# The feed-forward part of a banded-attention stage, spread over six units of 128 tokens in place of four

## The chip, the cores and the metric

The kernel is one program on one core of a Trainium2 chip. Its time is the device time of one execution in microseconds (us); lower is better. The engines are TensorE (PE; PEld is its weight load), VectorE (DVE), ScalarE (ACT), GpSimd (POOL) and SyncE (SP, which here only issues DMAs). Each runs its own instructions in program order, and they hand work to each other by semaphores: `wait_ge(sem, n)` holds an engine's queue until the semaphore has counted to n.

## What is computed

The program is two blocks of two layers each: a state-space scan, a two-layer transformer with local attention, a second state-space layer, and a routed feed-forward layer, with layer norms between them. The change touches only the transformer, which the kernel calls stage 1. For 8 sequences of 512 tokens of width 128, and for each of two layers l:

```python
h = shift_token(x)                      # second half of the channels one token late
q, k, v = jnp.split(h @ wqkv[l], 3, axis=-1)            # 8 heads of 64
q, k = rotary_xpos(l2norm(q) * q_scale[l], l2norm(k) * k_scale[l])
o = local_attention(q, k, v)            # window 64 and the one before, softmax
x = x + o @ wo[l]
h = shift_token(x)
h = (h - mean(h)) / sqrt(var(h) + 1e-5) * ln_g[l] + ln_b[l]
a, g = jnp.split(h @ w1[l] + b1[l], 2, axis=-1)
x = x + (a * gelu(g)) @ w2[l] + b2[l]
```

The inner width of the feed-forward part is 341, padded to three chunks of 128.

## The kernel before

Stage 1 (`stage1`) works on turns and units. A turn n is one layer of one sequence (16 turns: 8 sequences of layer 0, then 8 of layer 1); a unit k is one tile of 128 tokens of a turn (4 to a turn, 64 in all), and j = k mod 4 is its place in the turn. Each engine has one loop over k, written out by hand, in which the work on several units is interleaved: in pass k of the loop, PE transposes the probabilities of unit k (L808) and the output of unit k-1 (L802), makes the scores of unit k+1 (mask L783, products L791), multiplies the probabilities of unit k with the values (`outputs`, L840), transposes q and k of unit k+2 (L825) and projects unit k+3 (L773). ACT copies the transposed probabilities (L945), takes inverse norms (L929, L931), copies the transposed output (L962), computes exponentials (L938), copies q and k (L953, L955), and squares (L924). DVE takes the row maxima (L1092) and their scaled negatives (L1094), normalises the output (L1102, L1103), rotates q and k (L1067 to L1069), copies v (L1086), sums squares (L1075) and clips them (L1080). POOL adds the rotated halves (L1022, L1025) and scales k (L1031).

The feed-forward part of a turn follows its attention, in passes of the next turn and the one after. Its steps, in their order, and their place before the change (j is that of the pass; "front" is ahead of the scores, or on ACT and DVE ahead of the exponentials and row maxima; "end" is behind the unit's other work):

- project_out (PE L848) and its addition to z (DVE L1108): end of j=0. It is followed by three DMAs on SP that shift the tokens (`shift_tokens`, L741 to L743).
- statistics (DVE L1114 to L1117), then the root (POOL L1036): end of j=1.
- norm (DVE L1124), transpose_normed (PE L857), scale_normed (ACT L975): front of j=2.
- three chunks of w1 (`up_chunk`, PE L869), each read out by gate_chunk (ACT L981) and value_chunk (DVE L1132) before the next, since they share two PSUM banks (VALUE and GATE) with the transposes of q and k: chunk 0 at the end of j=2, chunk 1 at the front of j=3, chunk 2 at its end.
- gelu (ACT L985): end of j=3. The function needs another activation table, so a table load stands on either side of it.
- apply_gates (DVE L1137), between the row maxima and the rotation, then down (PE L882, in bank GATE) and its addition to z (DVE L1108): j=0 of the turn after.
- add_b2 (POOL L1040): j=1.

At j=1, front, PE also transposes z of the next turn (L759) and ACT copies it (L968, L970). PSUM bank psF serves the transposes of outputs and of z and project_out in turn.

Of the kernel before, what the change touches and what calls it, by code (L numbers as in the profile page):

```python
# [664 lines left out]
def stage1(nc, z, con, w):  # L665
# [8 lines left out]
    with ExitStack() as ctx:  # L674
# [78 lines left out]
        def _(pe):  # L753
# [57 lines left out]
            def transpose_qk(k):  # L811
# [3 lines left out]
                if j == 1 and is_turn(n - 2):  # L815
                    pe.wait_ge(S.z_ffn, n - 1)
                if j == 2 and is_turn(n - 1):
                    pe.wait_ge(S.fnT, n)
                if j == 3 and is_turn(n - 1):
                    chunk_taken(n - 1, 1)  # L820
# [7 lines left out]
            def outputs(k):  # L828
# [3 lines left out]
                ahead = min(k + 3, UNITS)  # L832
                for r in range(2):
                    pe.wait_ge(PT[r], k + 1)
                    for sem in ((S.rot_q, S.sq_q), (S.rot_k, S.sq_k))[r]:
                        pe.wait_ge(sem, ahead)
                    for p in range(PAIRS):
                        for half in range(2):
                            q = half * WINDOW
                            last = pe.matmul(psA[q:q + WINDOW, r, p * DV:(p + 1) * DV], probT[:, r, p, q:q + WINDOW],  # L840
                                             (v_skew, v)[half][:, j, 2 * p + r, :], start=True, stop=True, skip_group_check=True)
                    last.then_inc(av[r], 1)
# [9 lines left out]
            def transpose_normed(n):  # L852
                pe.wait_ge(S.fn, n + 1)
                pe.wait_ge(S.qT, min((n + 1) * TILES + 4, UNITS))
# [5 lines left out]
            def up_chunk(n, c):  # L860
                pe.wait_ge(S.fnT, n + 1)
                ahead = min((n + 1) * TILES + (5, 5, 6)[c], UNITS)
                pe.wait_ge(S.qT, ahead)
                pe.wait_ge(S.kT, ahead)
                if c:
                    chunk_taken(n, c - 1)
                for g in range(2):
# [8 lines left out]
            def down(n):  # L876
                pe.wait_ge(S.hid, n + 1)
                pe.wait_ge(S.kT, min((n + 2) * TILES + 3, UNITS))
# [7 lines left out]
            for k in range(-AHEAD, UNITS + 2 * TILES):  # L886
# [4 lines left out]
                if is_unit(k - 1):  # L891
                    transpose_output(k - 1)
                if j == 1 and is_turn(n + 1):
                    transpose_z(n + 1)
                if j == 2 and is_turn(n - 1):
                    transpose_normed(n - 1)
                if j == 3 and is_turn(n - 1):
                    up_chunk(n - 1, 1)
                if is_unit(k + 1):
                    scores(k + 1)  # L900
                if is_unit(k):
                    outputs(k)
                if is_unit(k + 2):
                    transpose_qk(k + 2)
                if is_unit(k + 3):
                    project(k + 3)
# [1221 lines left out]
```

## Time and profile before

| | |
|---|---|
| median of 3 runs | 2156.57 us (2156.45 to 2159.44) |
| profiled execution | 2161.68 us |
| its span, first to last instruction | 2159.9 us |
| mean granted TensorE clock | 0.798 |
| busy over the span | PE 69%, DVE 57%, ACT 46%, POOL 33% |

Stage 1 is the stretch from about 375 to 1450 us of the span. A row of the timeline is: start in us from the span's start, duration in us, engine, line, operation, what is written and read, shapes, how many instructions in a row; in brackets the idle time of that engine just before it and what ended it. A wait is put down to the semaphore that came last. The granted clock is the share of TensorE's full clock that it was given: 1.00 is 2.4 GHz, 0.50 is 1.2 GHz.

### The profile page before, as it was taken

How to read it: one execution, taken by the hardware profiler on the slowest of the kernel's cores; microseconds unless marked ns; L12 is line 12 of the kernel's file. 1: busy time of each engine (PE TensorE's matmuls, PEld its weight loads, DVE VectorE, ACT ScalarE, POOL GpSimd, SP SyncE). 2: the span in 40 equal slices, each digit the busy share in tenths (PEclk: the TensorE clock that was granted, in tenths of full speed). 3: DMA queues.
4: the chain of work that ended last, by engine and by line, in shares of the span. 5: the costliest groups of instructions: out<-in, count | busy, mean ns of one | idle time of the engine just before them, and what ended most of it. 6: DMA issues, size and time to landing. Idle time of an engine off the chain costs nothing. (4 is left out here: it accounts for less than half of the span.)

```text
span 2159.9 us, 31197 instructions
## 1 busy us (share of the span) xinstructions
PE 1490.3 (69%) x9867; PEld 948.5 (44%) x9931; DVE 1236.9 (57%) x3171; ACT 986.8 (46%) x2106; POOL 719.6 (33%) x738
## 2 busy tenths in 40 slices
PE   3477882777877777877777877631888888844485
PEld 1244441454544555544555544520344433323475
DVE  5788875675565655565655565417555555552364
ACT  5555544555555555555555555415322223232352
POOL 1577773332222222222222222103221222235465
PEclk9577765898988888988989988865877777755697
DMA  1000002010001010001010001015000000001320
GB/s 45 1 1 1 1 1 81 21 28 19 16 19 23 18 23 19 15 19 23 19 22 20 15 19 23 11 35 178 5 10 6 5 0 0 0 1 42 95 65 16
DMA packets 44999, 51.74 MB, mean 24 GB/s; under 512 B 21025, under 2 KB 32163, under 8 KB 44722
## 3 DMA queue, kind: packets, MB, share of 16 engines
q1 hardware_dynamic: 42066, 43.53, 7.7%
q0 software_dynamic: 2784, 6.35, 0.9%
q8 instruction: 78, 1.28, 0.2%
q14 instruction: 71, 0.58, 0.1%
HBM read 17.15 MB, written 11.97 MB: 13 GB/s over the span
## 5 line engine op out<-in xcount | busy, mean ns | idle before, releaser
L938 ACT ACTIVATE a_prob<-a_psS,a_nmax,a_rc 128x128 f32<-128x128 f32 x512 | 192.3, 456 | 178.0 <-DVE a_nmax L1094 177.5
L1022 POOL TENSOR_TENSOR a_qr<-a_cq,a_sq_rot 128x512 f32<-128x512 f32 x64 | 81.3, 1271 | 466.4 <-DVE a_sq_rot L1069 466.4
L1092 DVE TENSOR_REDUCE a_mraw<-a_psS 128x4 f32<-128x512 f32 x128 | 87.8, 686 | 226.3 <-PE a_psS L791 225.9
L773 PE MATMUL a_psA<-s_wqkv,a_hT 128*128 128x512 f32 x384 | 185.5, 620 | 9.1 <-issue 1.5
L1031 POOL TENSOR_TENSOR a_krn<-a_ck,a_rc 128x512 f32<-128x512 f32 x64 | 66.7, 1042 | 163.5 <-issue 145.0
L869 PE MATMUL a_psT<-a_fnT,s_up 128*128 128x512 f32 x192 | 97.3, 630 | 31.2 <-DVE a_hid L1132 14.8
L1470 POOL TENSOR_TENSOR s_Cdec<-s_dec,s_xc 64x512 f32<-64x512 f32 x32 | 42.7, 1335 | 224.1 <-ACT s_dec L1438 224.1
L427 POOL TENSOR_TENSOR s_root<-s_ss,con_sb 128x4 f32<-128x4 f32 x104 | 104.7, 1007 | 32.3 <-DVE s_ss L384 28.6
L520 PE MATMUL s_psY<-s_hC,con_sb 128*128 128x320 f32 x208 | 111.8, 646 | 0.0
L945 ACT COPY a_probT<-a_psS 128x512 f32<-128x512 f32 x128 | 69.5, 606 | 86.2 <-PE a_psS L808 86.0
L857 PE MATMUL a_psT<-con_sb,a_fn 128*128 128x128 f32 x64 | 17.9, 435 | 130.7 <-DVE a_fn L1124 130.7
L773 PEld LDWEIGHTS a_psA<-s_wqkv,a_hT 128*128 128x128 f32 x384 | 69.8, 195 | 86.5 <-issue 84.5
L1025 POOL TENSOR_TENSOR a_ck<-a_ck,a_sk_rot 128x512 f32<-128x512 f32 x64 | 81.5, 1273 | 79.0 <-DVE a_sk_rot L1069 79.0
L791 PE MATMUL a_psS<-a_kT,a_qT 64*64 64x128 f32 x2048 | 96.8, 344 | 0.0
L434 POOL TENSOR_TENSOR s_hC<-s_Cs,s_h 128x320 f32<-128x320 f32 x104 | 85.1, 821 | 32.6 <-DVE s_sq L379 31.7
L1434 ACT ACTIVATE s_E<-s_psE 128x512 f32<-128x512 f32 x32 | 19.0, 593 | 168.1 <-PE s_psE L1367 168.1
L414 DVE TENSOR_TENSOR_SCAN s_h<-s_dA,s_dBx 128x352 f32<-128x352 f32 x104 | 93.2, 896 | 3.8 <-DVE s_dBx L409 0.2
L474 ACT COPY s_Cs<-s_psC 128x320 f32<-128x320 f32 x104 | 44.2, 425 | 107.1 <-POOL s_hC L434 93.8
L791 PEld LDWEIGHTS a_psS<-a_kT,a_qT 64*64 64x64 f32 x2048 | 76.7, 174 | 33.0 <-issue 33.0
L840 PE MATMUL a_psA<-a_v_skew,a_probT 128*64 128x65 f32 x1024 | 91.0, 255 | 0.0
L840 PE MATMUL a_psA<-a_v,a_probT 128*64 128x65 f32 x1024 | 91.0, 255 | 0.0
L502 PE MATMUL s_psS<-s_sq,w_norm_ones 128*128 128x36 f32 x208 | 53.2, 348 | 52.7 <-DVE s_sq L379 52.4
(277 smaller groups left out, 4060.5 us busy)
## 6 DMA issues: line engine op xcount, KB each, us to landing
a_v_skew<-a_v SPq DMA_DIRECT2D x112, 130.0 KB, 2.4
by_expert<-s_pad SPq DMA_DIRECT2D x1, 5050.5 KB, 27.3
e_blk<-by_expert SPq DMA_DIRECT2D x39, 129.5 KB, 2.1
s_wts<-ew SPq DMA_DIRECT2D x8, 515.0 KB, 8.5
a_ft<-y_tok SPq DMA_DIRECT2D x16, 128.0 KB
s_xin<-xn_tok SPq DMA_DIRECT2D x8, 256.0 KB, 2.3
a_ft<-y_tok SPq DMA_DIRECT2D x16, 127.0 KB
s_wqkv<-wqkv SPq DMA_DIRECT2D x1, 1536.0 KB, 8.3
```

What stands on the lines that cost most here:

```text
L414: step(dve, dve.tensor_tensor_scan(half(h[:, q, c, :], i), half(dA[:, c, :], i), half(dBx[:, q, c, :], i), 0.0, ALU.mult, ALU.add), S.h, m ...
L427: pool.tensor_tensor(root[:, i, :], ss[:, i, :], con["mhalf"][:, 0:HALF_B], ALU.pow).then_inc(S.root, 1)
L434: pool.tensor_tensor(by_chunk(hC[:, n, :]), by_chunk(Cs[:, n, :]), state_of(h[:, g % 2, :, :], n, 0), ALU.mult).then_inc(S.hC, 1)
L520: pe.matmul(psY[:, g % 2, 0:GW], con["ident"], hC[:, n, :], start=False, stop=n == N - 1).then_inc(S.Y, 1)
L773: pe.matmul(psA[:, i, :], h, w["wqkv"][:, layer(n), i, :], start=True, stop=True).then_inc(sem, 1)
L791: last = pe.matmul(psS[q:q + WINDOW, r, p * P:(p + 1) * P], qT[f, p, q:q + WINDOW], kT[f, p, keys], start=False, stop=True, skip_group_che ...
L840: last = pe.matmul(psA[q:q + WINDOW, r, p * DV:(p + 1) * DV], probT[:, r, p, q:q + WINDOW], (v_skew, v)[half][:, j, 2 * p + r, :], start=T ...
L869: last = pe.matmul(psT[:, g, :], up_of(n)[:, first:first + P], fnT[:, :], start=True, stop=True)
L938: last = act.activation(prob[:, r, p, :], psS[:, r, p * P:(p + 1) * P], ACT.Exp, bias=nmax[:, r, p:p + 1], scale=rc[:, k % 4, h:h + 1])
L1022: pool.tensor_tensor(qr[:, :], cq[:, :], sq_rot[:, :], ALU.add).then_inc(S.qr, 1)
L1025: pool.tensor_tensor(ck[:, :], ck[:, :], sk_rot[:, :], ALU.add).then_inc(S.kr, 1)
L1092: step(dve, dve.tensor_reduce(mraw[:, r, :], psS[:, r, :].rearrange("p (h c) -> p h c", h=PAIRS), AX.X, ALU.max, negate=True), S.mraw, 2 * ...
```

## The change

On PE, ACT, DVE and POOL the steps of the feed-forward part are put into other passes; no operation is added or removed. The places are now:

- project_out and its addition: end of j=0 as before, now with nothing of an earlier turn's `down` ahead of it; the DMAs of SP are unchanged.
- statistics: end of j=1 as before.
- norm: j=2, no longer at the front but between the row maxima and the rotation; transpose_normed and scale_normed: end of j=2.
- chunk 0: front of j=3; chunk 1: end of j=3; chunk 2: front of j=0 of the turn after.
- gelu: end of that j=0.
- apply_gates, down and the addition: j=1 of the turn after, the addition behind the statistics of the turn that follows; add_b2: j=2.

With them go the waits that guard the shared banks. On ACT copy_output now comes ahead of the inverse norms in every pass, and ACT's loop runs four passes longer. `outputs` takes its half r as an argument and is called for both in the order it had.

```diff
--- before.py
+++ after.py
@@ -812,12 +812,10 @@
                 n, j = divmod(k - 2, TILES)
                 if j == 0 and is_turn(n - 2):
                     chunk_taken(n - 2, 2)
-                if j == 1 and is_turn(n - 2):
+                if j == 2 and is_turn(n - 2):
                     pe.wait_ge(S.z_ffn, n - 1)
-                if j == 2 and is_turn(n - 1):
-                    pe.wait_ge(S.fnT, n)
                 if j == 3 and is_turn(n - 1):
-                    chunk_taken(n - 1, 1)
+                    chunk_taken(n - 1, 0)
                 for bank, src, made, taken, sem in ((0, qr, S.qr, S.qT, S.qt), (1, krn, S.krn, S.kT, S.kt)):
                     pe.wait_ge(made, k + 1)
                     at_least(pe, taken, k)
@@ -825,21 +823,19 @@
                         last = pe.transpose(psT[:, bank, p * P:(p + 1) * P], src[:, p * P:(p + 1) * P], con["ident"])
                     last.then_inc(sem, 1)
 
-            def outputs(k):
+            def outputs(k, r):
                 n, j = divmod(k, TILES)
                 pe.wait_ge(S.v, k + 1)
                 pe.wait_ge(skew[j], (n + 1) * (32 if j else 16))
-                ahead = min(k + 3, UNITS)
-                for r in range(2):
-                    pe.wait_ge(PT[r], k + 1)
-                    for sem in ((S.rot_q, S.sq_q), (S.rot_k, S.sq_k))[r]:
-                        pe.wait_ge(sem, ahead)
-                    for p in range(PAIRS):
-                        for half in range(2):
-                            q = half * WINDOW
-                            last = pe.matmul(psA[q:q + WINDOW, r, p * DV:(p + 1) * DV], probT[:, r, p, q:q + WINDOW],
-                                             (v_skew, v)[half][:, j, 2 * p + r, :], start=True, stop=True, skip_group_check=True)
-                    last.then_inc(av[r], 1)
+                pe.wait_ge(PT[r], k + 1)
+                for sem in ((S.rot_q, S.sq_q), (S.rot_k, S.sq_k))[r]:
+                    pe.wait_ge(sem, min(k + 3, UNITS))
+                for p in range(PAIRS):
+                    for half in range(2):
+                        q = half * WINDOW
+                        last = pe.matmul(psA[q:q + WINDOW, r, p * DV:(p + 1) * DV], probT[:, r, p, q:q + WINDOW],
+                                         (v_skew, v)[half][:, j, 2 * p + r, :], start=True, stop=True, skip_group_check=True)
+                last.then_inc(av[r], 1)
 
             def project_out(n):
                 pe.wait_ge(S.oT, (n + 1) * TILES)
@@ -851,7 +847,7 @@
 
             def transpose_normed(n):
                 pe.wait_ge(S.fn, n + 1)
-                pe.wait_ge(S.qT, min((n + 1) * TILES + 4, UNITS))
+                pe.wait_ge(S.qT, min((n + 1) * TILES + 5, UNITS))
                 at_least(pe, S.value, n * KH)
                 for j in range(TILES):
                     last = pe.transpose(VALUE[:, j * P:(j + 1) * P], fn[:, j, :], con["ident"])
@@ -859,11 +855,13 @@
 
             def up_chunk(n, c):
                 pe.wait_ge(S.fnT, n + 1)
-                ahead = min((n + 1) * TILES + (5, 5, 6)[c], UNITS)
+                ahead = min((n + 1) * TILES + (5, 6, 6)[c], UNITS)
                 pe.wait_ge(S.qT, ahead)
                 pe.wait_ge(S.kT, ahead)
                 if c:
                     chunk_taken(n, c - 1)
+                else:
+                    at_least(pe, S.z_ffn, n)
                 for g in range(2):
                     first = (g * KH + c) * P
                     last = pe.matmul(psT[:, g, :], up_of(n)[:, first:first + P], fnT[:, :], start=True, stop=True)
@@ -875,7 +873,7 @@
 
             def down(n):
                 pe.wait_ge(S.hid, n + 1)
-                pe.wait_ge(S.kT, min((n + 2) * TILES + 3, UNITS))
+                pe.wait_ge(S.kT, min((n + 2) * TILES + 4, UNITS))
                 pe.wait_ge(S.gate, (n + 1) * KH)
                 for j in range(TILES):
                     for c in range(KH):
@@ -890,28 +888,29 @@
                     transpose_probabilities(k, 1)
                 if is_unit(k - 1):
                     transpose_output(k - 1)
+                if j == 0 and is_turn(n - 2):
+                    up_chunk(n - 2, 2)
                 if j == 1 and is_turn(n + 1):
                     transpose_z(n + 1)
+                if j == 3 and is_turn(n - 1):
+                    up_chunk(n - 1, 0)
+                if is_unit(k + 1):
+                    scores(k + 1)
+                if is_unit(k):
+                    outputs(k, 0)
+                    outputs(k, 1)
+                if is_unit(k + 2):
+                    transpose_qk(k + 2)
+                if is_unit(k + 3):
+                    project(k + 3)
+                if j == 0 and is_turn(n - 1):
+                    project_out(n - 1)
+                if j == 1 and is_turn(n - 2):
+                    down(n - 2)
                 if j == 2 and is_turn(n - 1):
                     transpose_normed(n - 1)
                 if j == 3 and is_turn(n - 1):
                     up_chunk(n - 1, 1)
-                if is_unit(k + 1):
-                    scores(k + 1)
-                if is_unit(k):
-                    outputs(k)
-                if is_unit(k + 2):
-                    transpose_qk(k + 2)
-                if is_unit(k + 3):
-                    project(k + 3)
-                if j == 0 and is_turn(n - 2):
-                    down(n - 2)
-                if j == 0 and is_turn(n - 1):
-                    project_out(n - 1)
-                if j == 2 and is_turn(n - 1):
-                    up_chunk(n - 1, 0)
-                if j == 3 and is_turn(n - 1):
-                    up_chunk(n - 1, 2)
 
         @block.scalar
         def _(act):
@@ -986,21 +985,21 @@
                 load_ln_exp(nc, act)
 
             load_ln_exp(nc, act)
-            for k in range(-AHEAD, UNITS + TILES):
+            for k in range(-AHEAD, UNITS + 2 * TILES):
                 n, j = divmod(k, TILES)
                 if is_unit(k):
                     copy_probabilities(k, 0)
                     copy_probabilities(k, 1)
+                if is_unit(k - 1):
+                    copy_output(k - 1)
                 if is_unit(k + 2):
                     inverse_norms(k + 2)
-                if is_unit(k - 1):
-                    copy_output(k - 1)
+                if j == 0 and is_turn(n - 2):
+                    gate_chunk(n - 2, 2)
                 if j == 1 and is_turn(n + 1):
                     copy_z(n + 1)
-                if j == 2 and is_turn(n - 1):
-                    scale_normed(n - 1)
                 if j == 3 and is_turn(n - 1):
-                    gate_chunk(n - 1, 1)
+                    gate_chunk(n - 1, 0)
                 if is_unit(k + 1):
                     exponentials(k + 1, 0)
                     exponentials(k + 1, 1)
@@ -1008,11 +1007,12 @@
                     copy_qk(k + 2)
                 if is_unit(k + 3):
                     squares(k + 3)
+                if j == 0 and is_turn(n - 2):
+                    gelu(n - 2)
                 if j == 2 and is_turn(n - 1):
-                    gate_chunk(n - 1, 0)
+                    scale_normed(n - 1)
                 if j == 3 and is_turn(n - 1):
-                    gate_chunk(n - 1, 2)
-                    gelu(n - 1)
+                    gate_chunk(n - 1, 1)
 
         @block.gpsimd
         def _(pool):
@@ -1043,7 +1043,7 @@
                 n, j = divmod(k, TILES)
                 if is_unit(k + 2):
                     scale_k(k + 2)
-                if j == 1 and is_turn(n - 2):
+                if j == 2 and is_turn(n - 2):
                     add_b2(n - 2)
                 if is_unit(k + 3):
                     combine(k + 3)
@@ -1139,18 +1139,20 @@
             dve.wait_ge(w["S"].tab, LAYERS)
             for k in range(-AHEAD, UNITS + 2 * TILES):
                 n, j = divmod(k, TILES)
-                if j == 2 and is_turn(n - 1):
-                    norm(n - 1)
+                if j == 0 and is_turn(n - 2):
+                    value_chunk(n - 2, 2)
                 if j == 3 and is_turn(n - 1):
-                    value_chunk(n - 1, 1)
+                    value_chunk(n - 1, 0)
                 if is_unit(k + 1):
                     row_max(k + 1, 0)
                 if is_unit(k):
                     normalise_output(k)
                 if is_unit(k + 1):
                     row_max(k + 1, 1)
-                if j == 0 and is_turn(n - 2):
+                if j == 1 and is_turn(n - 2):
                     apply_gates(n - 2)
+                if j == 2 and is_turn(n - 1):
+                    norm(n - 1)
                 if is_unit(k + 3):
                     rotate(k + 3, 0)
                     copy_v(k + 3)
@@ -1158,16 +1160,14 @@
                     sum_squares(k + 3, 1)
                     sum_squares(k + 3, 0)
                     clip(k + 3)
-                if j == 0 and is_turn(n - 2):
-                    add_to_z(n - 2, GATE, S.down, S.z_ffn)
                 if j == 0 and is_turn(n - 1):
                     add_to_z(n - 1, psF[:, 0, :], S.wo, S.z_att)
                 if j == 1 and is_turn(n - 1):
                     statistics(n - 1)
-                if j == 2 and is_turn(n - 1):
-                    value_chunk(n - 1, 0)
+                if j == 1 and is_turn(n - 2):
+                    add_to_z(n - 2, GATE, S.down, S.z_ffn)
                 if j == 3 and is_turn(n - 1):
-                    value_chunk(n - 1, 2)
+                    value_chunk(n - 1, 1)
 
 
 def layout1(a, np):
```

## Rows read from the trace of the kernel before

**Rows 1.** Windows: stretch, its us, busy PE PEld DVE ACT POOL (count), PEclk, DMA.

```profile
506.70:1349.96 843.26, 628.19 (x5722) 435.30 (x5776) 488.95 (x1105) 459.66 (x1001) 215.35 (x182) 0.88 0.09 20
960.99:978.41 17.42, 15.75 (x155) 12.74 (x158) 9.95 (x19) 8.10 (x19) 4.81 (x4) 0.95 0.05 11
978.41:996.24 17.83, 9.89 (x97) 6.89 (x100) 11.04 (x32) 7.60 (x18) 4.57 (x4) 0.82 0.13 30
996.24:1009.60 13.36, 11.82 (x103) 6.99 (x106) 8.69 (x18) 8.09 (x19) 3.58 (x3) 0.98 0.10 21
1009.60:1025.67 16.07, 10.72 (x97) 6.78 (x100) 7.93 (x17) 11.57 (x21) 3.58 (x3) 0.84 0.08 18
427.37:436.52 9.15, 7.83 (x95) 5.32 (x98) 7.83 (x16) 6.81 (x18) 3.60 (x3) 1.00 0.14 31
```

**Rows 2.** Waits in the stretch from 506.7 to 1350 us: total, times, longest.

```profile
PE a_psT L857 <- DVE a_fn L1124: 98.8, 13, 7.6
...
PE a_psS L783 <- ACT a_probT L945: 60.5, 13, 4.7
```

**Rows 3.** Timeline of DVE, one steady turn.

```profile
964.57 1.76 DVE L1137 TENSOR_TENSOR a_hid<-a_hid,a_gl 128x1536 f32<-128x1536 f32 x1
966.24 0.69 DVE L1067 TENSOR_TENSOR a_cq<-a_psA,s_rot_tab 128x512 f32<-128x512 f32 x1
...
970.75 0.68 DVE L1108 TENSOR_TENSOR y_tok<-y_tok,a_psT 128x512 f32<-128x512 f32 x1
...
978.41 0.69 DVE L1092 TENSOR_REDUCE a_mraw<-a_psS 128x4 f32<-128x512 f32 x1 [3.94 <-PE a_psS L791]
...
981.11 0.16 DVE L1094 TENSOR_TENSOR a_nmax<-a_mraw,a_rc 128x4 f32<-128x4 f32 x1
...
987.02 0.86 DVE L1114 BATCH_NORM_STATS2 a_fstats<-a_ft 128x6 f32<-128x128 f32 x4
...
989.12 0.17 DVE L1117 TENSOR_SCALAR a_frstd<-a_frstd 128x4 f32<-128x4 f32 x1
990.41 1.83 DVE L1124 TENSOR_SCALAR a_fn<-a_ft,a_fmean,a_frstd 128x128 f32<-128x128 f32 x4 [1.13 <-POOL a_frstd L1036]
```

**Rows 4.** Timeline of ACT, the same turn.

```profile
983.15 0.62 ACT L955 COPY a_kT<-a_psT 128x512 f32<-128x512 f32 x1
983.64 1.12 ACT L924 ACTIVATE a_sq<-a_psA 128x512 f32<-128x512 f32 x2
...
993.46 0.78 ACT L975 ACTIVATE a_fnT<-a_psT,s_up 128x512 f32<-128x512 f32 x1 [5.38 <-PE a_psT L857]
...
1017.87 1.28 ACT L985 ACT_TABLE_LOAD   x1
1019.17 1.48 ACT L985 ACTIVATE a_gl<-a_gl 128x1536 f32<-128x1536 f32 x1
...
1021.96 1.07 ACT L945 COPY a_probT<-a_psS 128x512 f32<-128x512 f32 x2
...
1023.30 0.57 ACT L962 COPY a_oT<-a_psF 128x512 f32<-128x512 f32 x1
```

**Rows 5.** Timeline of PE, the same turn.

```profile
970.01 3.74 PE L848 MATMUL a_psF<-s_wo,a_oT 128*128 128x128 f32 x32
...
976.27 0.63 PE L759 MATMUL a_psF<-con_sb,y_tok 128*128 128x128 f32 x4 [0.91 <-ACT a_oT L962]
...
977.26 1.10 PE L791 MATMUL a_psS<-a_kT,a_qT 64*64 64x128 f32 x32
...
1002.03 1.96 PE L869 MATMUL a_psT<-a_fnT,s_up 128*128 128x512 f32 x4 [0.53 <-ACT a_kT L955]
...
1006.13 1.96 PE L869 MATMUL a_psT<-a_fnT,s_up 128*128 128x512 f32 x4 [0.84 <-DVE a_hid L1132]
...
1023.63 1.99 PE L791 MATMUL a_psS<-a_kT,a_qT 64*64 64x128 f32 x32
```

**Rows 6.** Timeline of DVE behind the last unit.

```profile
1418.96 0.87 DVE L1114 BATCH_NORM_STATS2 a_fstats<-a_ft 128x6 f32<-128x128 f32 x4 [11.05 <-DMA a_ft<-y_tok]
```

## Prediction

> **What bounds the kernel now.** I read the windows first. Call interval j the stretch from the first row maximum that DVE takes in the pass of place j to the one in the next pass. 13 steady turns take 843.26 us, 64.87 each [rows 1]. One of them, from 960.99 on, splits into 17.42, 17.83, 13.36 and 16.07 us, while a unit without any feed-forward work takes 9.15 [rows 1]. So 4 x 9.15 = 36.6 us of a turn are attention and 28.3 are what the feed-forward part adds. PE is busy 48.2 of 64.87 us and DVE 37.6 (628.19/13 and 488.95/13), so neither is full: the turn is a chain that runs from engine to engine. The waits say where. PE stands 7.6 us once a turn until DVE has normed the tokens, and 4.7 us once until ACT has copied the probabilities [rows 2]. The timelines show the reasons. In interval 1, statistics (987.02 to 989.29), POOL's root, norm (990.41, 1.83 us), transpose and scaling (993.46, 0.78) follow each other, all of them ahead of the next scores in the queues [rows 3, 4]. In interval 3, ACT finishes the gate chunk, loads a table, does gelu, and loads the table back, 1017.87 to 1021.96, with the copy of the probabilities behind it [rows 4]. After both stops the granted clock is 0.5 for a while: the scores at 1023.63 take 1.99 us [rows 5], and intervals 1 and 3 have a mean clock of 0.82 and 0.84 where the plain unit has 1.00 [rows 1]. In interval 0, PE has down and project_out (3.74 us, [rows 5]) one behind the other.
>
> **The change, interval by interval.** I lay the new order over the timeline of the unit that starts at 978.41, which runs undisturbed at full clock up to its statistics [rows 3]; times are from its first row maximum. Its marks: second maximum scaled at 2.86; copy of k ends at 5.36; squares end at 6.35 [rows 3, 4]. PE's projection ends at about 5.0.
>
> Interval 0 (now: chunk 2 read out before it begins, project_out, gelu). ACT runs gelu right behind the squares, without the gate chunk that stood between: 6.35 + 4.09 (1017.87 to 1021.96) = 10.45. The two copies of probabilities take 1.07, the copy of the output, now ahead of the inverse norms, 0.57 more: 12.0 [rows 4]. The transposes of z wait for that copy and start at 12.15; from their start (976.27) to the row maximum (978.41) are 2.14 [rows 3, 5]. Interval: 14.3, before 17.42. PE meanwhile does project_out (5 to 8.6), the transposes of the probabilities, and those of the output, which wait for the addition to z: done at about 10.3. So gelu lies beside project_out, and ACT decides by 1.8 us.
>
> Interval 1 (apply_gates, statistics, down, its addition). DVE's queue: 2.86, apply_gates 1.76 (from 2.78 to 4.54), rotation to clip 4.51 (966.24 to 970.75): 9.0. Statistics to the end of L1117 2.27: 11.2. Addition 0.68: 11.9 [rows 3]. The next row maximum stands behind it, and this is a wait that the change adds for all that follows: row maxima, exponentials, PE. PE itself would be ready: down, not in these rows but about 2.8 at full clock (24 of project_out's 32 matmuls, which take 3.74, [rows 5]), starts behind the copy of k at 5.4 and the next scores are there at about 11.4. So DVE decides: 11.9, before 17.83. POOL's root (about 1.0, the idle time between L1117 and norm, 1.13, less its hand-overs) and then scale_k end at about 1.5 of the next interval, when PE wants that k.
>
> Interval 2 (norm behind the row maxima, transpose and scaling at the end, chunk 0 at the next front). The outputs are long done when it begins, which brings the second maximum forward by 0.2. Norm costs DVE 1.83 at most and rotation has 0.4 of idle time ahead of it; DVE is not last. Squares end at about 6.1, scaling 0.78: 6.9. Chunk 0 on PE 1.96: 9.0, and from the end of a chunk to the row maximum are 1.51 (1008.09 to 1009.60): 10.5 [rows 1, 4, 5]. Before: 13.36.
>
> Interval 3 (chunk 1 at the end, chunk 2 at the front). This is the old interval 2 with its number of chunks. From the end of the copy of k (just before 1002.03, where PE waited for it) to 1009.60 are 7.7 [rows 1, 5]; 5.36 + 7.7 = 13.1. Before: 16.07.
>
> New turn: 14.3 + 11.9 + 10.5 + 13.1 = 49.8, 15.1 less. The floor that supports it: four plain units at 9.15 already contain 7.83 of PE work each, and project_out, down, three chunks, and the transposes of z and of the normed tokens add about 3.7 + 2.8 + 5.9 + 1.3 = 13.7, so PE needs some 45 us [rows 1, 5].
>
> The waits that move with the banks (chunk taken, z_ffn, qT and kT counts) cost nothing: each producer ends in an earlier interval, the nearest being the readout of chunk 2 at about 12.4 of interval 3, 0.7 ahead of its end. If that cover went, the q transposes would slip by the difference. add_b2 on POOL moves behind scale_k of the next pass and delays only a sum that DVE makes ready later. SP's queue is not touched.
>
> **The clock.** PE stands still for 7.6 and 4.7 us now and the clock falls after both; pauses of 0.9 (976.27) are passed at mean clock 0.95 or more [rows 1, 2, 5]. The new interval 0 leaves a pause of 1.8 us, between these. If the clock falls there, z transposes and scores take up to twice as long (scores 1.99 in place of 1.10, so some 1 to 1.8 us with the rest) and the outputs after them delay interval 1 by about 0.9: 2.3 a turn. I take half of it, 1.1, since the pause is nearer to 0.9 than to 4.7, and keep 0 and 2.3 for the range.
>
> **The sum**, against the profiled execution. 13 turns x 15.07 = 196. The first turn with a feed-forward part has no down yet, so its interval 0 gains nothing: 12. The last turn has intervals 0 and 1: (17.42 + 17.83) - (14.3 + 11.9) = 9. Behind the last unit, gelu and apply_gates of the turn before leave the way to project_out, 4.1 + 1.8 = 6, and the chain from there on stays as it is. Clock: -14. Together 209, so 2161.7 - 209 = 1952.7 by its own time. The profiled execution is 5.1 over the median of the runs: **1948**.
>
> **A rule weighed against this.** The Trainium skill (ScalarE: Activation LUTs, What ACT_TABLE_LOAD costs) has a switch of tables at about 2.66 us, the load plus a drain of 1.38. The rows have 1.28 for the load and gelu starts 0.02 later [rows 4]; the measurement decides. By the page the gelu block would be some 2.7 longer, on the path of interval 0: an estimate of 36 us more over the turns.
>
> **The rivals.**
> (a) The clock falls in every turn in interval 0, and the pauses of interval 3 add to it. For it: the pause is twice as long as any that was passed. 13 x 1.2 more: 1964, and up to 1975 if interval 2 suffers too. Chance 0.2.
> (b) Statistics has to wait for the shifted tokens. Behind the last unit, DVE stood 11.05 us from its addition to z to the landing [rows 6]. The new order adds at about 9.4 of interval 0 and wants the tokens at 9.0 of interval 1, 13.9 later: 2.8 us in hand. Every us of landing above 13.9 holds DVE and all behind it, 13 us in all; were it 18, 2000. Against: no statistics in the steady turns waits today, at 12.5. Chance 0.08.
> (c) Slower than before: the denser schedule makes many short pauses instead of two long ones, and TensorE is kept at 1.2 GHz through them. The price: the scores show 1.99 at that clock against 1.10 at full [rows 5], and at such ratios I estimate a turn's 45 us of PE work at some 85. The turn is 49.8 + 35f for a share f at 1.2 GHz, and passes 64.87 at f = 0.43; at 0.6 it is 71, and the kernel takes 2240. Against: the plain unit has pauses of 1.3 us in 9.15 (9.15 - 7.83) and a clock of 1.00 [rows 1]. Chance 0.02. By the Trainium skill (TensorE: Matmul & The Clock Gate, A second HAM failure mode) such micro-idles between groups of matmuls do make the clock go up and down; by the row of the plain unit they do not here.
> (d) The change does not hide what it moves: DVE or POOL is slower beside the other (norm 1.83 beside POOL's scale_k), hand-overs that I count as hidden come to 2 us more in each interval: 1948 + 14 x 7 = 2046 at most, 2000 as its middle. Chance 0.1.
>
> **How the numbers follow.** Forecast as worked out, within 1920 and 1962: 0.6. Its low end is no clock loss (1934) and another us off each turn, since my hand-overs are rounded up. (a) 0.2, (b) 0.08, (d) 0.1, (c) 0.02. The range reaches through (a) and the nearer half of (b) and (d), to 1990: 1918 to 1990. A measurement of this kernel can tell 0.2%, about 4 us, from no change. Only (c) is slower; with 0.01 for what I have not seen, slower 0.03, within 0.2% 0.01, faster 0.96.
>
> **What would show it.** Row maxima 14.3, 11.9, 10.5 and 13.1 us apart; both waits of [rows 2] gone from PE, and in their place one of about 2 us for the output's copy at the transposes of z; in interval 1 the row maximum right behind DVE's addition, with no idle time; gelu beside project_out; mean clock of the turns from 0.88 to about 0.97. Wrong would be: idle time on DVE before statistics (b), a clock under 0.9 (a, c), intervals 0 and 1 that add up to more than 30 (d).

## The result, and the profile after

| | before | after |
|---|---|---|
| median | 2156.57 us | 1950.7 us (1945.26 to 1952.12, 3 runs) |
| profiled execution | 2161.68 us | 1945.26 us |
| span, granted clock | 2159.9 us, 0.798 | 1943.5 us, 0.834 |
| busy PE, DVE, ACT, POOL | 69, 57, 46, 33% | 75, 63, 51, 37% |

The ratio is 0.9035, 95% interval 0.9006 to 0.9065: 206 us less; 1948 was forecast. First the windows of the kernel after, same columns as [rows 1]: the 13 steady turns, four intervals of one turn, and one interval 0 in which the clock fell.

```profile
492.30:1157.60 665.30, 599.78 (x5774) 405.12 (x5776) 483.33 (x1105) 457.53 (x1001) 215.66 (x182) 0.98 0.11 25
...
850.73:865.05 14.32, 12.09 (x132) 9.36 (x133) 7.87 (x17) 12.06 (x22) 3.59 (x3) 1.00 0.06 14
865.05:876.79 11.74, 11.12 (x128) 8.28 (x130) 11.11 (x29) 6.95 (x17) 2.98 (x3) 1.00 0.20 43
876.79:887.76 10.97, 10.24 (x98) 6.10 (x96) 9.52 (x22) 8.08 (x19) 6.43 (x6) 1.00 0.12 26
887.76:900.85 13.09, 11.61 (x104) 6.72 (x106) 8.70 (x19) 8.11 (x19) 3.59 (x3) 1.00 0.10 22
900.85:916.50 15.65, 13.43 (x130) 10.12 (x132) 7.87 (x18) 12.05 (x22) 3.59 (x3) 0.90 0.06 14
```

A turn takes 51.2 us (665.30/13) in place of 64.87, with the same instructions on DVE, ACT and POOL (the counts of the first row are those of [rows 1]) and nearly the same busy time there (DVE 483 us, before 489). PE's busy time fell from 628 to 600 us; its mean granted clock in these turns is 0.98, before 0.88. Of the waits in that stretch the two stops of [rows 2] are gone, and PE's longest is now this one, 25.1 us in total:

```profile
PE a_psF L759 <- ACT a_oT L961: 25.1, 13, 2.0
```

The timeline of ACT in interval 0 of that turn answers to [rows 4]: gelu directly behind the squares, then the copies.

```profile
855.96 1.13 ACT L923 ACTIVATE a_sq<-a_psA 128x512 f32<-128x512 f32 x2
857.11 1.28 ACT L984 ACT_TABLE_LOAD   x1
858.40 1.49 ACT L984 ACTIVATE a_gl<-a_gl 128x1536 f32<-128x1536 f32 x1
...
861.20 1.07 ACT L944 COPY a_probT<-a_psS 128x512 f32<-128x512 f32 x2
862.16 0.61 ACT L961 COPY a_oT<-a_psF 128x512 f32<-128x512 f32 x1
```

PE beside it answers to [rows 5]: project_out is done before gelu is, and the pause is in front of the z transposes.

```profile
855.56 3.73 PE L844 MATMUL a_psF<-s_wo,a_oT 128*128 128x128 f32 x32
...
860.29 0.63 PE L802 MATMUL a_psF<-con_sb,a_o 128*128 128x128 f32 x4
862.91 0.63 PE L759 MATMUL a_psF<-con_sb,y_tok 128*128 128x128 f32 x4 [1.99 <-ACT a_oT L961]
```

And DVE at the end of interval 1: no idle time between the statistics, the addition and the next row maximum.

```profile
876.12 0.17 DVE L1117 TENSOR_SCALAR a_frstd<-a_frstd 128x4 f32<-128x4 f32 x1
876.20 0.68 DVE L1108 TENSOR_TENSOR y_tok<-y_tok,a_psT 128x512 f32<-128x512 f32 x1
876.79 0.68 DVE L1092 TENSOR_REDUCE a_mraw<-a_psS 128x4 f32<-128x512 f32 x1
877.51 0.91 DVE L1094 TENSOR_TENSOR a_nmax<-a_mraw,a_rc 128x4 f32<-128x4 f32 x1
```

### The profile page after: what moved, and what is told of

Same layout as the page of the kernel before. It is cut to its first block and busy times, and to the rows that moved or that the text cites. A ratio compares the mean times of both kernels' runs of the same rounds, so it can differ in the third digit from the quotient of the medians.

```text
span 1943.5 us, 31340 instructions
## 1 busy us (share of the span) xinstructions
PE 1452.8 (75%) x9931; PEld 910.3 (47%) x9931; DVE 1230.2 (63%) x3171; ACT 984.5 (51%) x2106; POOL 720.2 (37%) x738
## 5 line engine op out<-in xcount | busy, mean ns | idle before, releaser
L867 PE MATMUL a_psT<-a_fnT,s_up 128*128 128x512 f32 x192 | 95.9, 623 | 24.6 <-DVE a_hid L1132 13.1
L1031 POOL TENSOR_TENSOR a_krn<-a_ck,a_rc 128x512 f32<-128x512 f32 x64 | 66.7, 1043 | 92.2 <-issue 78.1
L502 PEld LDWEIGHTS s_psS<-s_sq,w_norm_ones 128*128 128x128 f32 x208 | 43.8, 258 | 91.1 <-DVE s_sq L379 88.5
L1504 DVE SCALAR_TENSOR_TENSOR s_acc<-s_craw,s_small,s_acc 64x512 f32<-64x512 f32 (+1 forms) x96 | 82.7, 862 | 3.4
L1075 DVE TENSOR_REDUCE a_ss<-a_sq 128x8 f32<-128x512 f32 x128 | 81.2, 676 | 0.0
L791 PE MATMUL a_psS<-a_kT,a_qT 64*64 64x128 f32 x2048 | 77.9, 295 | 0.0
L923 ACT ACTIVATE a_sq<-a_psA 128x512 f32<-128x512 f32 x128 | 73.4, 632 | 8.9 <-PE a_psA L773 8.6
```

The source lines that it names most:

```text
L502: pe.matmul(psS[:, i, 0:(N + 1) * HALF_B], w["norm_ones"], flat(sq[:, i, :, :]), start=True, stop=True).then_inc(S.ones, 1)
L867: last = pe.matmul(psT[:, g, :], up_of(n)[:, first:first + P], fnT[:, :], start=True, stop=True)
L1504: ins = dve.scalar_tensor_tensor(out=acc[r, g, :], in0=craw[r, g, TAPS - 1 - t:TAPS - 1 - t + SEQ], scalar=cw[r, g, TAPS - 1 - t:TAPS - t] ...
```

## The experiments

All times are medians beside the kernel before on the same chip, or one execution where no interval is given. "Stage" is from the first row maximum to the end of the last add_b2 in the profile, read the same way in each: 1056.3 us before, 847.8 after. The code behind stage 1 is the same in all runs and took from 700.5 to 713.5 us, so of a single execution the stage and its intervals say more than the whole time. Edits are shown in their main lines.

**a_again**: the changed kernel unaltered, on one chip with a_fill, a_zlate and a_both.

> The changed kernel as it is, on the chip of the three kernels beside it, to compare them with. 1951, interval 0 at 14.3 in the turns where the clock holds and 15.5 to 16.1 where it falls; intervals 1 to 3 at 11.7, 11.0 and 13.1.

1952.24 us (6 runs), ratio 0.9046 [0.9024, 0.9069]; stage 847.7. Its profiled execution spans 1951.2 us, 7.7 more than the first one. The difference lies behind stage 1 (710.4 against 700.5 us there, 710.2 before), in code that the change doesn't touch. So the stage gained 208.5 us, and the 216 us between the two profiled executions contain some 8 that aren't the change's.

**b_order**: one part alone, in the kernel before.

```diff
+                if is_unit(k - 1):
+                    copy_output(k - 1)
                 if is_unit(k + 2):
                     inverse_norms(k + 2)
-                if is_unit(k - 1):
-                    copy_output(k - 1)
```

> The kernel before with one part of the change alone: ACT copies the transposed output ahead of the inverse norms. By the chain theory (each interval ends with the last of its waits, as laid out in the prediction) the z transposes of interval 0 wait for that copy and it comes only some 0.2 us earlier there, because the output's transpose ends at about the same time as ACT's inverse norms: 13 x 0.2 = 3 us. The prediction priced this part at nothing outside interval 0; but the very first interval of the stage went from 14.2 to 10.5 us with the change, and there the copy stood behind inverse norms that waited for DVE's clip, so I expect the same 3.6 to 4.5 us here. Together 2149 to 2152. By the rival (the first interval became shorter because the clock happened to hold) nothing: 2156.

2155.68, ratio 0.9995 [0.9982, 1.0008]: by the time of the runs no difference that can be told, which is the rival's number and not the 2149 to 2152 expected. In the profile the stage is 6.3 us shorter (1050.0). Most of that is the stage's first interval 0, 10.56 us in place of 14.19, and this repeats: it is 14.19 in the kernel before and in b_down and b_norm, which keep the old order, and 10.6 or less in every run with the new one. So the part is real and small, and this is where the prediction, which priced it at nothing, missed some 4 us.

**b_down**: the last part alone (apply_gates, down and its addition from j=0 to j=1, add_b2 to j=2).

```diff
-                if j == 0 and is_turn(n - 2):
-                    down(n - 2)
                 if j == 0 and is_turn(n - 1):
                     project_out(n - 1)
+                if j == 1 and is_turn(n - 2):
+                    down(n - 2)
...
-                if j == 0 and is_turn(n - 2):
+                if j == 1 and is_turn(n - 2):
                     apply_gates(n - 2)
```

> The kernel before with the last part of the feed-forward work alone moved: apply_gates, down, its addition and add_b2 one pass later (j=1, add_b2 at j=2); norm, chunks and gelu stay. Chain theory: interval 0 loses down (2.9 us on PE between projection and project_out), from 17.4 to about 14.5; interval 1 is still the serial way statistics, root, norm, transpose, scaling, and gets apply_gates' extra 0.35 us on DVE, while the addition fits into the wait for the root: 17.8 to 18.2. Sum of a turn 62.4, 13 turns x 2.5 = 32 us: 2124. Rival (the clock is what costs, and a pass with down in it keeps TensorE busy through the stop of interval 1): interval 1 shrinks too, by 1 us or more, below 2112. Rival (what counts is that the work is spread, each part giving its share of the 206 us): about 2090.

2117.46. Its windows, intervals 0 to 3 of one turn:

```profile
692.10:705.81 13.71, 12.66 (x132) 9.90 (x134) 7.85 (x18) 8.00 (x19) 3.59 (x3) 0.96 0.06 13
705.81:724.55 18.74, 12.62 (x124) 9.29 (x124) 13.99 (x34) 7.73 (x18) 5.81 (x5) 0.91 0.13 28
724.55:737.62 13.07, 11.59 (x104) 6.70 (x104) 8.67 (x19) 8.11 (x19) 3.60 (x3) 1.00 0.10 22
737.62:753.61 15.99, 11.01 (x98) 6.76 (x98) 7.93 (x18) 11.58 (x21) 3.59 (x3) 0.92 0.08 18
```

This is the shortest of the 13 turns, which take 61.5 to 63.6 us and 62.3 on average, where 62.4 was expected. Here interval 0 lost more than down's 2.9 (3.7), and interval 1 grew by 0.9, not by 0.4: the order of the chain theory, with sizes off by up to one us. Interval 1 didn't shrink in any turn (18.7 to 19.1), against the clock rival.

**b_norm**: the first part alone (norm and transpose within j=2, chunk 0 at the front of j=3), with chunks 1 and 2 and gelu left at the end of j=3.

```diff
                 if j == 2 and is_turn(n - 1):
-                    up_chunk(n - 1, 0)
+                    transpose_normed(n - 1)
                 if j == 3 and is_turn(n - 1):
+                    up_chunk(n - 1, 1)
                     up_chunk(n - 1, 2)
```

> The kernel before with the first part alone moved: norm between row maxima and rotation of j=2, transpose and scaling at its end, chunk 0 at the front of j=3, chunks 1 and 2 both at its end, gelu still at the end of j=3, down still at j=0: four units as before. Chain theory: interval 1 falls from 17.8 to about 11.0 (DVE's statistics, then the row maximum), interval 2 to 10.5, but interval 3 grows from 16.1 to about 20, since two chunks and gelu stand one behind the other ahead of the copy of the probabilities, and the clock falls behind that stop; interval 0 stays at 17.4. Turn 59, saved 6 x 13 = 78 us and some 6 in the first and last turn: 2070 to 2080. Rival (the stop of interval 1 was the whole loss, the rest of the change is decoration): interval 3 stays near 16 and the time is near 1990.

2096.3, slower than I expected. Windows of one turn, and ACT in its interval 3:

```profile
682.60:700.01 17.41, 16.22 (x154) 13.29 (x156) 9.95 (x19) 8.12 (x19) 4.82 (x4) 0.91 0.05 10
700.01:710.83 10.82, 9.69 (x128) 6.71 (x128) 9.10 (x27) 6.83 (x17) 2.55 (x2) 1.00 0.22 48
710.83:722.88 12.05, 9.79 (x66) 5.91 (x68) 8.94 (x22) 8.29 (x19) 5.51 (x5) 0.86 0.11 23
722.88:743.87 20.99, 14.74 (x102) 8.52 (x104) 8.68 (x18) 12.27 (x22) 3.69 (x4) 0.83 0.06 14
```

```profile
735.41 0.69 ACT L980 ACTIVATE a_gl<-a_psT,s_up 128x512 f32<-128x512 f32 x1 [4.24 <-PE a_psT L869]
736.12 1.28 ACT L984 ACT_TABLE_LOAD   x1
737.41 1.48 ACT L984 ACTIVATE a_gl<-a_gl 128x1536 f32<-128x1536 f32 x1
738.91 1.28 ACT L219 ACT_TABLE_LOAD   x1
740.20 1.07 ACT L944 COPY a_probT<-a_psS 128x512 f32<-128x512 f32 x2
```

Interval 1 fell to 10.8 as expected, and 4.9 of its 7.0 us came back in interval 3: chunk 1, its readout, chunk 2, its readout and gelu in one row, the copy of the probabilities behind them. Intervals 2 and 3 are each 1 to 1.6 over my estimate, with clocks of 0.86 and 0.83. The two partial kernels take 41 and 62 us off the stage, 103 together; the whole change takes 208.5. So about half of it is left for what neither has, the third chunk and gelu in passes of their own, which is what six units give over four, and for b_order's 6. That half is a difference; no run has both parts together, or the third chunk and gelu alone.

**a_nogelu**: the changed kernel, `ACT.Identity` in place of `ACT.Gelu` and no table loads, so it leaves gelu out of what it computes.

> The changed kernel with the gelu block made short: the same ACT instruction over 1536 columns with the identity in place of gelu, and no table loads; so gelu is left out of what is computed. Chain theory: ACT decided interval 0 by about 2 us; without the two loads (2.6 us) PE's project_out decides, z transposes start at about 11.0 in place of 12.2, and interval 0 is 13.2 in place of 14.3, in all turns, since the pause of TensorE is then under 1 us and the clock holds. Against the mean of 15.3 that is 2.1 x 13 = 27 us, and some 5 in the tail: about 1918. Rival (gelu is wholly hidden beside project_out): interval 0 stays at 14.3, with the clock as before, about 1948.

1915.37. Interval 0 in its second steady turn:

```profile
538.90:551.93 13.03, 12.12 (x130) 9.36 (x132) 7.86 (x17) 9.49 (x20) 3.59 (x3) 1.00 0.06 13
```

13.03 to 13.44 in every turn, clock 1.00, with a pause of 0.7 to 0.8 us in place of 1.9 to 2.0 ahead of the z transposes. So gelu isn't wholly hidden: its table loads hold interval 0 by 1.2 us, and by the clock's fall as well.

**a_fill**: two matmuls more, ahead of the z transposes.

```diff
+                    if is_turn(n - 2):
+                        pe.wait_ge(S.kT, k + 2)
+                        for bank in range(2):
+                            pe.matmul(psT[:, bank, :], up_of(n)[:, 0:P], fnT[:, :], start=True, stop=True)
                     transpose_z(n + 1)
```

> The changed kernel with two more matmuls of 512 columns (0.98 us each at full clock) put on TensorE into the pause of interval 0, ahead of the z transposes; their result is thrown away. If the pause of 1.8 to 2.0 us makes the clock fall (prediction's clock term and rival a), the clock holds in every turn and interval 0 is 14.3 to 14.5 everywhere, against a mean of 15.3: 9 to 12 us less although work is added, about 1940. If something else makes it fall (the chunks, the phase of the program), interval 0 keeps its two lengths and grows by up to 0.3: 1952 to 1956.

1939.25, ratio 0.8985 [0.8956, 0.9015]: 13 us less than a_again, by added work. The same interval in a_fill, then in a_again:

```profile
539.80:554.05 14.25, 13.83 (x134) 10.00 (x136) 7.87 (x17) 12.05 (x22) 3.59 (x3) 1.00 0.06 13
```

```profile
540.20:556.01 15.81, 13.68 (x130) 10.28 (x132) 7.86 (x17) 12.06 (x22) 3.59 (x3) 0.89 0.06 14
```

In a_fill interval 0 takes 14.25 to 14.66 us in all turns, at 1.00; in a_again it takes 15.4 to 15.9 in 8 of the 13. So it is the pause that makes the clock fall, in those turns where it does: with the pause filled it falls in none. Why it held in the other turns, whose pause is as long (1.9 to 2.0 us), no run shows. The Trainium skill (TensorE: Matmul & The Clock Gate, What's actually happening) says that the throttled state is the default and activity releases it; the two rows agree, with 1.00 where the matmuls were added and 0.89 where they were not.

**a_zlate** and **a_both**: better orders. In a_zlate transpose_z comes behind the scores; a_both also reads out chunk 1 ahead of the sums of squares on DVE.

```diff
-                if j == 1 and is_turn(n + 1):
-                    transpose_z(n + 1)
                 if j == 3 and is_turn(n - 1):
                     up_chunk(n - 1, 0)
                 if is_unit(k + 1):
                     scores(k + 1)
+                if j == 1 and is_turn(n + 1):
+                    transpose_z(n + 1)
...
                     rotate(k + 3, 1)
+                if j == 3 and is_turn(n - 1):
+                    value_chunk(n - 1, 1)
+                if is_unit(k + 3):
                     sum_squares(k + 3, 1)
```

> The changed kernel with the z transposes of j=1 moved behind the scores of that pass. Chain theory: the scores no longer wait for the copy of the transposed output and for the z transposes, but for the copies of the probabilities, which end at 11.5; interval 0 goes from 14.3 to 13.1, its pause from 2.0 to 1.3 us, so the clock holds and the mean goes from 15.3 to 13.1. ACT's copy of z then delays the first exponentials by 0.9 us, which interval 1 hides since DVE decides it: 11.7 to 12.0. 13 x 2.2 = 28, less up to 4: 1922 to 1928. Rival (PE decides interval 1 as much as DVE does): interval 1 grows by 0.9 and half of the gain is given back: about 1937.

> a_zlate, and DVE reads out chunk 1 at the end of j=3 ahead of the sums of squares in place of behind the clip. Chain theory: in interval 3 chunk 2 waits for that readout (8.7 + 0.75); ahead of the sums it is done at about 8.4, chunk 2 starts behind the output's transposes at 8.9, and the interval goes from 13.08 to 12.35, 0.7 x 14 = 10 us; together with a_zlate 1912 to 1918. Rival: DVE's sums, clip and the inverse norms, now 0.75 later, hold the next row maximum, and nothing is gained over a_zlate.

1927.58, ratio 0.8937 [0.8908, 0.8967], and 1913.27, ratio 0.8871 [0.8847, 0.8894]. PE in a_zlate:

```profile
548.54 0.79 PE L783 MATMUL a_psS<-s_mask,s_ident 128*128 128x512 bf16 x2 [1.01 <-ACT a_probT L944]
549.26 1.10 PE L791 MATMUL a_psS<-a_kT,a_qT 64*64 64x128 f32 x32
550.29 0.66 PE L759 MATMUL a_psF<-con_sb,y_tok 128*128 128x128 f32 x4
```

The pause is 1.0 us, the clock stays at 1.00, and interval 0 is 13.07. Interval 1 grows to 12.32, more than my 12.0, so about half of the 1.2 us that the order itself gives is given back, and the rest of the gain is the clock. In a_both interval 3 goes from 13.08 to 12.07, more than the 12.35 expected. a_both is 39 us faster than a_again.

**a_dve1** and **a_pe1**: what decides interval 1. One instruction more on DVE (a fill behind the addition, 0.59 us in the trace), or on PE (a matmul behind down).

```diff
                     add_to_z(n - 2, GATE, S.down, S.z_ffn)
+                    dve.memset(idle[:, :], 0.0)
```

```diff
                     down(n - 2)
+                    pe.matmul(VALUE, up_of(n - 2)[:, 0:P], fnT[:, :], start=True, stop=True)
```

> The changed kernel with one more DVE instruction at the end of j=1, a fill of an unused tile of 640 columns behind the addition (0.5 to 0.7 us; the trace will give its length). Chain theory: interval 1 is decided by DVE's queue, so it grows by the whole length of the instruction, 11.74 to about 12.4, in every turn; the other intervals stay. Rival (PE with down in it decides): interval 1 keeps 11.74 and absorbs it.

> The changed kernel with one more matmul of 512 columns (0.98 us at full clock) on TensorE behind down at j=1, its result unused. Chain theory: PE has its scores ready some 0.4 us before DVE takes the row maximum (prediction: 11.4 against 11.9), so interval 1 grows by 0.98 less that, about 0.5 to 0.6: 11.74 to 12.3. Rival (PE decides): it grows by the whole 0.98, to 12.7.

1962.57 and 1955.13; the stages are 851.8 and 851.6 against 847.7, of which 3.0 and 1.7 lie behind the last unit. With the DVE instruction interval 1 is 12.41 as expected, but interval 2 falls from 10.97 to 10.31: the sum, 22.71, is the same. The 13 turns take 664.7 us, in a_again 663.9. With the matmul, 12.32 and 10.58, sum 22.90, 0.2 more. So DVE's queue sets where the mark falls and not the length of the turn. The traces show what holds it: POOL's scale_k, by the same end in both. First the changed kernel, in the turn whose interval 1 begins at 865.05:

```profile
876.37 1.02 POOL L1036 TENSOR_TENSOR a_frstd<-a_frstd,con_sb 128x4 f32<-128x4 f32 x1 [2.29 <-DVE a_frstd L1117]
877.36 1.04 POOL L1031 TENSOR_TENSOR a_krn<-a_ck,a_rc 128x512 f32<-128x512 f32 x1
...
878.45 0.66 PE L823 MATMUL a_psT<-con_sb,a_krn 128*128 128x128 f32 x4 [0.32 <-POOL a_krn L1031]
...
878.45 3.14 ACT L937 ACTIVATE a_prob<-a_psS,a_nmax,a_rc 128x128 f32<-128x128 f32 x8 [2.62 <-DVE a_nmax L1094]
...
881.94 0.61 ACT L954 COPY a_kT<-a_psT 128x512 f32<-128x512 f32 x1
```

Then a_dve1 (DVE and POOL), in a turn whose interval 1 begins at 814.14 and whose clock holds as well:

```profile
827.21 0.29 DVE L1095 TENSOR_TENSOR a_nmax<-a_mraw,a_rc 128x4 f32<-128x4 f32 x1
```

```profile
825.45 1.02 POOL L1037 TENSOR_TENSOR a_frstd<-a_frstd,con_sb 128x4 f32<-128x4 f32 x1 [2.30 <-DVE a_frstd L1118]
826.44 1.04 POOL L1032 TENSOR_TENSOR a_krn<-a_ck,a_rc 128x512 f32<-128x512 f32 x1
```

Statistics, POOL's root, and scale_k behind it end 13.35 and 13.34 us after the beginning of interval 1. Only then do DVE's small product (ended 878.42 and 827.50) and PE's transposes of k go on. The path leads through the product: the exponentials wait for it and ACT then works with a single stop of 0.14 us up to the scaling of the normed tokens (883.38), while the transposes of k are done 2.8 us before ACT gets to their copy. No run moved POOL's own steps; whether root behind scale_k would shorten the turn was not tried.

**a_dma** and **a_dma2**: rival (b), the landing of the shifted tokens. a_dma puts a copy of the third DMA ahead, a_dma2 copies of the first two.

```diff
+                sp.dma_start(spare[:, :, 0:h], z[:, t:t + TILES, 0:h]).then_inc(S.shift, 16)
+                sp.dma_start(spare[1:P, :, h:D], z[0:P - 1, t:t + TILES, h:D]).then_inc(S.shift, 16)
```

> The changed kernel with a fourth DMA on SP ahead of the three that shift the tokens, a copy of the slow one (issued in 7.0 us) into an unused tile, waited for with them. Chain theory and the price of rival (b): statistics needs the tokens 13.9 us after the addition, landing takes 11.05 and now 18, so DVE stands about 4.2 us in interval 1 of each turn whose interval 0 is 14.3 and about 3 in the others: interval 1 at 15 to 16 us, 13 turns x 3.8 = 50 us and 7 each in the first and the last turn, about 2010. The stop also lets the clock fall. Rival (landing overlaps the issue, and the tokens have more time in hand than 2.8 us): interval 1 grows by less than 2 us, under 1980.

> The changed kernel with copies of the first two shift DMAs into an unused tile ahead of the three, waited for with them. In the run with a fourth small DMA the small one was issued in 0.7 us when it stood first, and the last of the three still took 7.0: so that time is the second DMA's transfer (127 KB in pieces of one row, at 15 to 18 GB/s in the windows) and not its own. Doubling the second should put landing at about 11 + 8 = 19 us behind the addition. Price of rival (b): statistics begins 19 - 14 = 5 us late, less 1.5 in turns whose interval 0 is long; interval 1 at 15 to 17 us, the clock falls there, 13 x 4.5 = 58 us and 8 each in the first and the last turn: about 2025. If the tokens have more in hand than 2.8 us, interval 1 shows it directly: its growth is the landing beyond what it had.

a_dma: 1953.3, where about 2010 was expected: no wait in the steady turns. SP shows why my reading of the 7.0 us was wrong:

```profile
857.19 0.69 SPq L742 DMA_DIRECT2D a_spare<-y_tok  x1
...
859.42 7.01 SPq L745 DMA_DIRECT2D a_ft<-y_tok  x1
```

The same small DMA takes 0.69 us to issue when it stands first, and 7.01 behind the others. a_dma2: 2044.56, 92 over a_again, where 73 was expected. In a turn whose interval 0 is undisturbed DVE waits where nothing waited before, and the interval behind it runs at a mean clock of 0.73:

```profile
739.36:756.29 16.93, 11.92 (x148) 8.94 (x148) 11.17 (x29) 6.96 (x17) 2.94 (x3) 1.00 0.20 45
756.29:768.87 12.58, 11.95 (x70) 6.88 (x72) 9.66 (x22) 8.30 (x19) 6.34 (x6) 0.73 0.10 22
```

```profile
753.55 0.87 DVE L1117 BATCH_NORM_STATS2 a_fstats<-a_ft 128x6 f32<-128x128 f32 x4 [5.09 <-DMA a_ft<-y_tok]
```

The mechanism and its price are real, and larger than one for one, since the clock falls behind the wait: for 5.1 us of waiting the turn grows by 6.8 (56.9 against 50.05). The 13 turns hold 69 of the 92 us; 10.5 more lie behind the last unit, where the tokens are waited for in any case. There DVE waits 17.3 us in place of 9.4, so landing is 8.0 later, and of these 5.1 show as a wait in the steady turn: 2.9 us were in hand. In the change itself DVE waits for tokens only in the last turn (2.99 us at 1178.24) and behind the last unit.

## Why the prediction was right, and where it was off

- **The turn.** Forecast 14.3, 11.9, 10.5, 13.1, together 49.8; measured with the clock up 14.3, 11.7, 11.0, 13.1, together 50.0 to 50.1.
- **Interval 0** by ACT's queue, gelu beside project_out, pause of 1.8 us: 1.99 us, ended by the output's copy, as written. a_nogelu shows that ACT decided it.
- **Interval 1**: the length was right, the reason only half. "So DVE decides" fell in a_dve1 as a statement on the turn. The step that failed is the one on POOL: scale_k was put at about 1.5 of the next interval, "when PE wants that k", and costed at nothing. It ends there (1.6), but DVE's product stands until it does, 0.75 us, and the exponentials with it. By the traces that is how interval 2 came out 0.5 us longer than 10.5.
- The prediction took its marks from the unit at 978.41, where scale_k had ended at 976.8 and the product (979.14) took 0.16. The plain unit of [rows 1] already had the hold, 0.82 us:

```profile
428.09 0.82 DVE L1094 TENSOR_TENSOR a_nmax<-a_mraw,a_rc 128x4 f32<-128x4 f32 x1
```

```profile
427.85 1.04 POOL L1031 TENSOR_TENSOR a_krn<-a_ck,a_rc 128x512 f32<-128x512 f32 x1 [0.67 <-POOL a_ck L1025]
```

- **Interval 3** by the old order of two chunks: 13.08 to 13.09.
- **The clock.** I took half of 2.3, that is 1.1 a turn. It fell in interval 0 in 9 of 13 turns, at 1.6 (51.7 against 50.1), which is 1.1 as well. That is luck: a price too high and a frequency too low that cancel. Rival (a) describes most of the turns, at less than its price.
- **Edges.** First turn 11.6 (61.00 to 49.36; forecast 12), last intervals 6.9 (33.03 to 26.15; forecast 9), drain 7.5 (66.7 to 59.2; forecast 6), first units 4.5 (forecast 0, b_order shows it). The new pair of last intervals is the 26.2 forecast, though in two errors that cancel: interval 0 13.1 for 14.3, interval 1 13.1 for 11.9, since the tokens land late. What was missed is the old pair, taken as 35.25 from a steady turn.
- **The total.** With 178.0 for the 13 turns (forecast 196 - 14 = 182) that is 208.5; forecast 209. The half us between them is luck too: the turns and the last intervals gave some 6 less than forecast, the first units and the drain 6 more.
- **The rivals.** (b) did not occur in the steady turns; its margin was there, 2.9 us, and a_dma2 shows what lies beyond. (c) did not occur: the denser turns have a mean clock of 0.98. (d) named DVE or POOL slower beside the other; that is the POOL step, at 0.5 us a turn and not 7.
- **The table switch.** By the figure of the Trainium skill (ScalarE: Activation LUTs, What ACT_TABLE_LOAD costs) interval 0 would have been longer by an estimated 2.7 us; gelu started 0.01 us behind the load (857.11 + 1.28, 858.40), and the trace decides against it once more.

## What to carry to other kernels

When no engine is full and the time is a chain from engine to engine, lay each moved step over an undisturbed unit of the old timeline, engine by engine, and take the last to arrive: four intervals came out within 0.5 us that way. Then look whether two engines that did not overlap in that unit will overlap in the new order, as POOL and DVE did here. Moving one half of such a chain can pile the other half up (b_norm); judge the parts together. A pause of 2 us on TensorE cost its own length and, in 8 or 9 of 13 turns, 1.6 us more in clock, while pauses of 1.0 us (a_zlate) cost none: fill the pause or reorder around it.

## What was not expected

- DVE's product of 128x4 elements, 0.16 us elsewhere, took 0.91 us in each of the 13 turns of the changed kernel and 0.29 in those of a_dve1, and ended each time 0.02 us behind POOL's scale_k: it stood until POOL's instruction was done. Its inputs are two SBUF tiles. Beside POOL's instructions in the changed kernel the row maxima, which read PSUM, took the same 0.68 to 0.69 us as alone, and the product for the output (L1103, one input in PSUM) the same 0.69. The Trainium skill (GPSIMD Engine Reference, Specifications) says that GpSimd's SBUF interfaces are shared with VectorE, with contention where a DVE instruction has two SBUF inputs; the traces agree beside scale_k. Beside POOL's root, of 128x4 elements, the product took 0.16 us in all 13 turns of b_norm, so not every instruction of POOL holds it.
- The issue time of a DMA on SP (7.0 us) was not its own: the same DMA was issued in 0.69 us when it stood first (a_dma).
- Adding two matmuls made a kernel 13 us faster (a_fill).
